# A transformer of six layers on eight cores: the order of all five engines' work placed anew

## What was changed

Every engine's list of the loop is put in another order; the operations and their number are the same. On TensorE the attention product of the first half follows the scores of the second half at once, the v projection of the first half comes after the k projection, that of the second half is placed around a transposition, the mask and scores of the first half come after the q projection of the second half, and the output projection of the first half stands between two pieces of the hidden rows. On VectorE the steps of the two inverse roots are spread among other work, the attention sum comes before the last root steps, a rotation stands between the subtraction of the maximum and the sum of the probabilities, and the norms and the normalising move. On ScalarE the scaled rows move from the beginning of the turn of unit i - 4 to near the end of that of unit i - 3, and both copies of the transposed probabilities come before the rows of X are split. On GpSimd the rotation sums and one weight split move. Root step 0 waits for the sums of k and then for those of q, and of the row root's steps only the first waits for the variance. The lags 65 and 115 of `finish` place it after all turns, as 7 and 104 did.

```diff
@@ -542,28 +542,25 @@
 
             spin(p_f, ident[:], 14)
             first_rows(1)
-            for i in range(UNITS + 7):
+            for i in range(UNITS + 65):
                 if i == 2:
                     spin(p_f, ident[:], 8)
                 for u in at(i, 2):
                     probs_transposed(CPU * u)
+                for u in at(i, 3):
+                    centred_rows(u)
+                for u in at(i, 2):
                     mask(CPU * u + 1)
-                for u in last_units(i, 7):
-                    finish(u)
-                for u in at(i, 2):
                     scores(CPU * u + 1)
-                for u in at(i, 1):
-                    project_high(CPU * u, 2)
-                for u in at(i, 3):
-                    centred_rows(u)
+                    attend(CPU * u)
                 if i == 1:
                     spin(p_f, ident[:], 10)
                 for u in at(i, 0):
                     project_high(CPU * u, 1)
-                for u in at(i, 1):
+                    project_low(CPU * u, 1)
+                for u in at(i, 1):
+                    project_high(CPU * u, 2)
                     project_low(CPU * u, 2)
-                for u in at(i, 0):
-                    project_low(CPU * u, 1)
                 if i == 1:
                     spin(p_f, ident[:], 5)
                 for u in at(i, 1):
@@ -573,11 +570,9 @@
                     project_low(CPU * u, 0)
                 for u in at(i, 1):
                     transposes(CPU * u, 0)
-                    mask(CPU * u)
-                for u in at(i, 2):
-                    attend(CPU * u)
-                for u in at(i, 1):
+                    project_high(CPU * u + 1, 2)
                     transposes(CPU * u + 1, 1)
+                    project_low(CPU * u + 1, 2)
                 if i == 0:
                     spin(p_f, ident[:], 5)
                 for u in at(i, 0):
@@ -585,27 +580,29 @@
                     project_low(CPU * u + 1, 1)
                 for u in at(i, 2):
                     probs_transposed(CPU * u + 1)
-                for u in at(i, 1):
-                    scores(CPU * u)
-                    project_high(CPU * u + 1, 2)
                 for u in at(i, 3):
                     rows_back(u)
-                for u in at(i, 1):
-                    project_low(CPU * u + 1, 2)
                 for u in at(i, 0):
                     project_high(CPU * u + 1, 0)
                     project_low(CPU * u + 1, 0)
+                for u in last_units(i, 65):
+                    finish(u)
+                for u in at(i, 1):
+                    mask(CPU * u)
+                    scores(CPU * u)
                 for u in at(i, 2):
                     attend(CPU * u + 1)
                 for u in at(i, 3):
                     hidden(u, 0)
+                for u in at(i, 2):
+                    out_projection(u, 0)
+                for u in at(i, 3):
                     hidden(u, 1)
                 for u in at(i, 1):
                     transposes(CPU * u + 1, 0)
                 for u in at(i, 3):
                     hidden(u, 2)
                 for u in at(i, 2):
-                    out_projection(u, 0)
                     out_projection(u, 1)
                 for u in at(i, 3):
                     ffn_out(u, 0)
@@ -772,8 +769,8 @@
                     wait(dve, W.root_step, STEPS * u + k - (k == 7))
                     if k == 0:
                         wait(dve, W.centred, min(CPU * u + CENTRED_BEFORE, CLOCKS))
+                        wait(dve, W.ssq_k, CPU * u + CPU)
                         wait(dve, W.ssq_q, CPU * u + CPU)
-                        wait(dve, W.ssq_k, CPU * u + CPU)
                         ins = v.tensor_scalar(s, ssq[:, u % 2, 0:width], 1e-24, ROOT_SCALE, ALU.max, ALU.mult)
                     elif k == STEPS - 1:
                         wait(dve, W.norm_q, CPU * (u - 1))
@@ -794,7 +791,8 @@
 
                 s, y, a, z, b, r = (one[:, u % 2, :] for one in (row_s, row_y, row_a, row_z, row_b, row_r))
                 for k in range(first, last):
-                    wait(dve, W.var_in, u + 1)
+                    if k == 1:
+                        wait(dve, W.var_in, u + 1)
                     wait(dve, W.row_step, ROW_STEPS * u + k - 1)
                     if k == 1:
                         ins = v.tensor_scalar(y.bitcast(I32), s.bitcast(I32), -0.5, MAGIC, ALU.mult, ALU.add)
@@ -880,75 +878,76 @@
                 v.tensor_tensor(x_tok[:, k, :], x_tok[:, k, :], p_q[:, 128 * k:128 * k + 128], ALU.add
                                 ).then_inc(W.fin_add, 1)
 
-            for i in range(UNITS + 104):
+            for i in range(UNITS + 115):
                 for u in at(i, 2):
                     softmax_inverse(CPU * u)
                 for u in at(i, 1):
                     root(u, 2, 3)
                     rotate_cos(CPU * u + 1, 1)
-                    root(u, 3, 6)
+                    root(u, 3, 5)
                 for u in at(i, 4):
                     gate(u, 0)
                 for u in at(i, 1):
-                    root(u, 7, 8)
-                    root(u, 6, 7)
+                    root(u, 5, 6)
                 for u in at(i, 4):
                     gate(u, 1)
+                for u in at(i, 1):
+                    root(u, 7, 8)
+                for u in at(i, 4):
                     gate(u, 2)
+                for u in at(i, 1):
+                    root(u, 6, 7)
+                for u in at(i, 3):
+                    add_attention(u, 0)
+                    add_attention(u, 1)
                 for u in at(i, 1):
                     root(u, 8, STEPS)
                     rotate_cos(CPU * u + 1, 0)
-                for u in at(i, 3):
-                    add_attention(u, 0)
-                    add_attention(u, 1)
                 for u in at(i, 4):
                     add_ffn(u, 1)
                     add_ffn(u, 0)
+                for u in at(i, 2):
+                    softmax_top(CPU * u + 1)
+                for u in at(i, 0):
+                    split_later_rows(u)
+                for u in at(i, 3):
+                    variance(u)
+                for u in at(i, 2):
+                    softmax_centre(CPU * u + 1)
+                for u in at(i, 3):
+                    row_root(u, 1, 2)
                 for u in at(i, 1):
                     rotate_sin(CPU * u + 1, 0)
-                for u in at(i, 2):
-                    softmax_top(CPU * u + 1)
-                for u in at(i, 0):
-                    split_later_rows(u)
-                for u in at(i, 2):
-                    softmax_centre(CPU * u + 1)
+                for u in at(i, 3):
+                    row_root(u, 2, 3)
+                for u in at(i, 2):
                     softmax_total(CPU * u + 1)
                     softmax_inverse(CPU * u + 1)
                 for u in at(i, 3):
-                    variance(u)
+                    row_root(u, 3, 5)
+                for u in at(i, 0):
+                    rotate_cos(CPU * u, 1)
+                for u in at(i, 3):
+                    row_root(u, 5, 6)
                 for u in at(i, 0):
                     rotate_sin(CPU * u, 1)
                 for u in at(i, 3):
-                    row_root(u, 1, 2)
-                for u in at(i, 0):
-                    rotate_cos(CPU * u, 1)
-                for u in at(i, 3):
-                    row_root(u, 2, 4)
-                for u in at(i, 0):
+                    row_root(u, 6, ROW_STEPS + 1)
+                for u in at(i, 0):
+                    rotate_sin(CPU * u, 0)
                     rotate_cos(CPU * u, 0)
-                for u in last_units(i, 104):
+                    norms(CPU * u, 1)
+                    norms(CPU * u, 0)
+                    norms(CPU * u + 1, 1)
+                for u in last_units(i, 115):
                     finish(u)
                 for u in at(i, 3):
-                    row_root(u, 4, 5)
-                for u in at(i, 0):
-                    rotate_sin(CPU * u, 0)
-                for u in at(i, 3):
-                    row_root(u, 5, 6)
-                for u in at(i, 0):
-                    norms(CPU * u, 0)
-                for u in at(i, 3):
-                    row_root(u, 6, ROW_STEPS + 1)
-                for u in at(i, 0):
-                    norms(CPU * u, 1)
+                    normalise(u)
+                for u in at(i, 0):
                     rotate_sin(CPU * u + 1, 1)
                 for u in at(i, 1):
                     softmax_top(CPU * u)
-                for u in at(i, 0):
-                    norms(CPU * u + 1, 1)
-                for u in at(i, 1):
                     softmax_centre(CPU * u)
-                for u in at(i, 3):
-                    normalise(u)
                 for u in at(i, 0):
                     norms(CPU * u + 1, 0)
                     root(u, 0, 1)
@@ -1127,43 +1126,45 @@
             for i in range(UNITS + 4):
                 for u in at(i, 1):
```

(95 more changed lines are left out.)

## What the kernel has to compute

```python
x = x + attn(_layernorm(x), w_q, b_q, w_k, b_k)          # causal, values are the rows themselves
x = x + ffn(_layernorm(x), ...)
# inside ffn:
for i in range(DEPTH):                                    # 6
    x = attn_layer(shift_tokens(x), Wqkv[i], q_scale[i], k_scale[i], Wo[i]) + x
    x = ffn_layer(shift_tokens(x), ln_g[i], ln_b[i], W1[i], b1[i], W2[i], b2[i]) + x

def attn_layer(x, Wqkv, qs, ksc, Wo):
    q, k, v = jnp.split(x @ Wqkv, 3, -1)                  # then (b, 16, n, 64)
    q, k = l2norm(q) * qs, l2norm(k) * ksc
    q = q * cos * scale + rotate_half(q) * sin * scale
    k = k * cos / scale + rotate_half(k) * sin / scale
    return local_attention(q, k, v).reshape(b, n, INNER) @ Wo

def local_attention(q, k, v):                             # w = 32, bk2 and bv2: own window and the one before
    sim = jnp.einsum('bhwie,bhwje->bhwij', bq, bk2) * QK_SCALE
    attn = jax.nn.softmax(jnp.where(mask, -jnp.finfo(sim.dtype).max, sim), -1)
    return jnp.einsum('bhwij,bhwje->bhwie', attn, bv2).reshape(b, h, n, d)

def ffn_layer(x, g, bln, W1, b1, W2, b2):
    xn = (x - mu) / jnp.sqrt(var + 1e-05) * g + bln
    a, gate = jnp.split(xn @ W1 + b1, 2, -1)
    return a * jax.nn.gelu(gate, approximate=False) @ W2 + b2
```

## The kernel as it stood

| | |
|---|---|
| median of 3 runs | 479.61 us (479.18 to 518.32) |
| profiled execution | 480.11 us, span of its slowest core 478.2 us |
| all cores | 475.5 to 478.2 us |
| TensorE busy | 446.1 us, 93% |
| VectorE busy | 408.0 us, 85% |
| ScalarE busy | 392.8 us, 82% |
| GpSimd busy | 327.3 us, 68% |
| one unit, from the last root step at 258.39 us to the next at 275.78 us | 17.39 us |

### Profiler output for the unedited kernel

One profiled execution on the slowest core, in us unless ns is written; L12 is line 12 of the kernel. 1 busy time (PEld: TensorE's weight loads), 2 busy tenths in 40 slices (PEclk: granted clock), 3 DMA queues, 4 the chain that ended last, 5 costly groups with the idle time before them and its releaser, 6 DMA issues.

```text
span 478.2 us, 15062 instructions; the slowest of 8 cores (475.5 to 478.2 us)
## 1 busy us (share of the span) xinstructions
PE 446.1 (93%) x5290; PEld 374.4 (78%) x5290; DVE 408.0 (85%) x1172; ACT 392.8 (82%) x775; POOL 327.3 (68%) x299
## 2 busy tenths in 40 slices
PE   8888989999999999999999999999999999999766
PEld 7776768888788788788788888878878878877654
DVE  3778889989989989899999998998998999997532
ACT  3636769989999989999989999989999898898740
POOL 5457987856887867887777887776986756747100
PEclk9999999999999999999999999999999999999985
DMA  6722001062001071101161100261100400110000
GB/s 153 203 89 87 25 25 34 23 205 85 23 26 34 24 241 48 39 11 35 45 221 47 47 18 19 71 214 29 45 19 19 135 27 9 46 36 20 29 0 23
DMA packets 20406, 30.24 MB, mean 63 GB/s; under 512 B 2158, under 2 KB 12396, under 8 KB 19692
## 3 DMA queue, kind: packets, MB, share of 16 engines
q1 hardware_dynamic: 19532, 27.70, 18.6%
q10 hardware_dynamic: 800, 1.57, 1.2%
HBM read 18.00 MB, written 0.26 MB: 38 GB/s over the span
## 4 chain that ended last, share of the span: by engine, by line
DVE 34%; issue 22%; POOL 19%; ACT 13%; PE 9%; DVEq 1%; DMA 1%; POOLq 0%; ACTq 0%
POOL rotated L1227 7%; DVE ssq L746 6%; POOL w_lo L1201 6%; POOL rotated L1241 5%; DVE probs L824 3%; DVE top L817 3%; ACT squares L1046 3%; DVE turned L739 3%; ACT L1080 2%; DVE rotated L727 2%; ACT pt L967 2%; POOL probs L1231 2%; ACT qbd L967 2%; DVE X L868 1%; DVE hid L859 1%
## 5 line engine op out<-in xcount | busy, mean ns | idle before, releaser
L1227 POOL TENSOR_TENSOR rotated<-rotated,turned 128x512 f32<-128x512 f32 x96 | 121.1, 1283 | 6.0 <-DVE rotated L727 6.0
L1231 POOL TENSOR_TENSOR probs<-probs,total 128x512 f32<-128x512 f32 x48 | 50.1, 1043 | 99.7 <-DVE total L836 99.7
L1241 POOL TENSOR_TENSOR rotated<-rotated,root_y 128x512 f32<-128x512 f32 x96 | 98.3, 1045 | 6.0 <-DVE root_y L781 5.8
L388 PE MATMUL bank<-w_lo,xs_hi 128*128 128x512 f32 x144 | 67.5, 469 | 2.5 <-DVE rotated L727 1.0
L465 PEld LDWEIGHTS bank<-pt,vring 128*64 128x64 f32 x1536 | 53.7, 139 | 18.9 <-ACT pt L967 16.2
L739 DVE TENSOR_TENSOR turned<-bank,tab 128x512 f32<-128x512 f32 x96 | 65.4, 682 | 2.3 <-ACT squares L1046 2.0
L727 DVE TENSOR_TENSOR rotated<-bank,tab 128x512 f32<-128x512 f32 x96 | 65.9, 689 | 1.2 <-ACT squares L1046 0.9
L746 DVE TENSOR_REDUCE ssq<-squares 128x8 f32<-128x512 f32 x96 | 64.6, 676 | 0.5 <-ACT squares L1046 0.3
L967 ACT ACTIVATE pt<-bank 64x512 f32<-64x512 f32 x96 | 56.6, 590 | 9.7 <-PE bank L447 8.1
L465 PE MATMUL bank<-pt,vring 128*64 128x64 f32 x1536 | 57.3, 227 | 7.0 <-ACT pt L967 7.0
L1046 ACT ACTIVATE squares<-bank 128x512 f32<-128x512 f32 x96 | 57.4, 598 | 6.9 <-PE bank L395 6.6
(11 more groups left out here) (122 smaller groups left out, 894.3 us busy)
## 6 DMA issues: line engine op xcount, KB each, us to landing
vring<-vring SPq DMA_DIRECT2D x48, 192.0 KB, 2.6
raw<-in_wqkv SPq DMA_DIRECT2D x5, 1536.0 KB, 9.8
wo<-in_wo SPq DMA_DIRECT2D x6, 512.0 KB, 6.7
w<-in_w SPq DMA_DIRECT2D x6, 341.0 KB
raw<-in_wqkv ACTq DMA_DIRECT2D x2, 768.0 KB, 9.1
vring<-vring SPq DMA_DIRECT2D x24, 64.0 KB, 2.3
qks<-in_qks SPq DMA_DIRECT2D x6, 128.0 KB, 2.8
w<-in_w SPq DMA_DIRECT2D x6, 128.0 KB
```

What stands on the lines that cost most here:

```text
L388: mm(dst[:], xh, w_lo[:, buf, cols], start=True, stop=False)
L1227: gp.tensor_tensor(x, x, turned[:, n % 2, s, :], ALU.add).then_inc((W.add_q, W.add_k)[s], 1)
L1241: gp.tensor_tensor(x, x, root_y[:, u % 2, first:first + HPC].unsqueeze(2).to_broadcast([128, HPC, DH]), ALU.mult).then_inc((W.norm_q, W.no ...
```

## Timing with the edit

The kernel needs nearly the same time, 0.24% less.

The kernel after takes 478.01 us (median of 20 runs) against 479.29 us for the kernel before (20 runs): ratio 0.9976, 95% interval 0.9968 to 0.9983. It is 0.24% faster, 1.3 us, where 9 to 10 us were forecast. The ratio is taken over the runs in the chip's usual state; two of the 20 before (506.95 and 518.32 us) and one after (487.74) were in a slower one. The span of its slowest core is 476.4 us (before 478.2).

A forecast was written before the change was run, and what follows sets the result against it. VectorE alone needs about 16.4 us a unit, but waits for TensorE's scores: 10.85 plus 5.85 makes 16.7, raised to about 17.0. Saving 0.4 us over 24 units gives 9 to 10 us: likeliest 470.5 us, 462 to 481.

The forecast's parts named there:

- the wait for the exponential: On VectorE, the sum of the second half's probabilities waits 0.84 us for the exponential; most of this was to go.
- ScalarE's row scaling: On ScalarE, the row scaling, moved late, was no longer to wait for the row root; no separate size given.
- Small gains at the root steps and at the later wait for the sums of q: On VectorE, spread root steps and the later wait for q were to give back perhaps 0.1 us more.
- the term for VectorE: VectorE's own work in a steady unit: alone it would need about 16.4 us.
- From the last root step to the first half's maximum: VectorE's stretch between these two points was to fall from 11.03 us to about 10.6 us.
- the rest of the unit: On VectorE, from the first half's maximum to the next last root step: 6.36 us before, about 5.85 left.
- busy share of 97%: TensorE's modelled busy share in the steady stretch, said to allow about 16.9 us a unit at best.
- The sum came to 16.7 us: Steady unit: 10.85 us to the first half's maximum and 5.85 after it, before frictions and TensorE's own fill.
- frictions: Allowance, together with TensorE's own fill, that raised the steady unit from 16.7 to about 17.0 us.
- the term for TensorE: TensorE, with two more products before the first half's scores end, was to finish them some 10.85 us from the root step.
- The way to the slower side: Waits of 0.4 us more at second-half scores and at attend: unit 17.8 us, kernel 489 us; slower had chance 0.11.

## Looking back

### Why the prediction missed the size of the gain

**The main cause.** The kernel went from 479.29 to 478.01 us, where 470.5 us were forecast. The new order does take the wait for the exponential from VectorE (0.84 us a unit). It spends that gain on a collision with GpSimd. The subtraction that makes the low part of the rows (X minus its high part, both in SBUF) now starts about 1.0 us before the end of the third of GpSimd's norms (three multiplications of q and k by the inverse roots), where it started 0.23 us before it. In both orders it ends 0.14 to 0.15 us behind that norm, so it takes 1.127 us in place of 0.379. This text calls that the hold. With the operation made one with a single SBUF input, in the same place and beside the same norms (the value of the low part is left out), it took 0.28 us and the kernel 462.3 us in place of 478.0; with the subtraction kept and moved one place later, and nothing else, 465.4 us. The same one-input form in the old order gained 2.4 us. So what was lost of the gain is this hold, and runs show it. That it is GpSimd that holds rests on the ends in four orders and on the one-input form, which is not held; no run moved or left out a norm.

The Trainium skill says of this, on the page "SBUF — State Buffer", section "Who interferes with whom", that a VectorE instruction with two SBUF inputs contends with a GpSimd instruction that reads SBUF, and one with at most one SBUF input outside the two-port modes does not. The trace agrees: in the steady stretch the two-input form ends 0.14 to 0.16 us behind the norm in each of the four orders, and the one-input form takes 0.28 us with a norm in progress.

**The chain that the hold makes.** The last step of the inverse root releases GpSimd's norms; 3.32 us after it began (257.49 to 260.81) they end, then the subtraction ends, and only then can VectorE take the maximum away from the scores, ScalarE form the exponentials and VectorE sum them. The rotation placed between the subtraction of the maximum and the sum was meant to fill the wait for the exponential. It does, but as it no longer stands ahead of the rows' subtraction, that one starts earlier and is held that much longer. With this rotation alone put back ahead of the maximum the subtraction was 0.36 us shorter and a wait of 0.33 us for the exponential came back, at 17.42 us a unit and 477.15 us in all.

**Point by point.**

- The wait of the sum of the probabilities for the exponential was to go: right. 13.4 us in 16 units before, none after.
- ScalarE's row scaling was to stop waiting for the row root: right; its 0.35 to 1.04 us of idle time in each unit (8.7 us in 16) are gone. What that was worth by itself was not tried.
- Small gains at the root steps and at the later wait for the sums of q, 0.1 us together: in part seen. The gap between the last sum of q and root step 0 went from 0.20 to 0.13 us.
- The step that failed is the term for VectorE. It was counted as the sum of its operations by their lengths in the old order, and the subtraction went in as 0.38 us. That length already ended at the norm's end; in another place beside the same norm it was 1.13. These 0.75 us cover the distance between the forecast and the measured unit, and more: 17.0 forecast, 17.46 measured, 16.72 with the hold away.
- From the last root step to the first half's maximum VectorE was to need 10.6 us. Measured 11.43 after (257.49 to 268.92), of which 0.76 are the hold, and 10.56 with the one-input form (249.37 to 259.93). The count of the other work was right; the rest of the unit took 6.03 us in both, for which 5.85 was said.
- TensorE was to be the next limit: it would end the first half's scores 10.85 us after the root step, VectorE would wait a few tenths for them, and its busy share of 97% would allow 16.9 us a unit at best. Wrong: the scores ended at 11.10 us with the hold and at 10.23 without, each time 0.33 us before VectorE took the maximum. With two matmuls of the v projection left out in every unit the unit stayed at 17.46 us, and without the hold it stayed at 16.72 us with them and without them. A unit of 16.72 is below what the 97% was said to allow. The share counts modelled ends, and it fell by only a third of the time of the matmuls left out.
- The sum came to 16.7 us before 0.3 us were added for frictions, and a unit with the hold away took 16.72. That nearness is luck in part: the term for TensorE was too high by some 0.3 us against VectorE's 10.56, the rest of the unit 0.18 too low.
- The way to the slower side was 0.4 us more at each of two places, VectorE waiting for the second half's scores and TensorE for the copies ahead of the attention product. It came to 0.14 us before the maximum (X ends at 259.06, the maximum starts at 259.20) and to 0.1 us a unit at the attention product (TensorE's weight loads waited 1.7 us for the copies in 16 units).
- The 1.3 us that were gained are no part of the gain forecast: the steady unit is 0.04 us longer than before on the mean of 19. On the slowest core of the kernel before one subtraction near the beginning was held for 2.42 us, which the kernel after does not show; from the third unit's last root step to the fourth's it took 19.44 us there and 17.46 after. The trace of the kernel before thus had the warning in it: the same instruction 0.38 us long in the steady stretch, and 1.17 to 2.43 us long at 66.5 to 67.4 us, where it starts with the third norm.

What sets the unit at 16.72 us once the hold is away was not tried. The trace of the run with the one-input form lists only 1.2 us of waits of VectorE for another engine from 110 to 390 us, so VectorE's own list is the likely limit.

### What to carry to other kernels

Before moving an operation of VectorE, ask whether it reads two SBUF tensors and which GpSimd instruction runs at its new place: if its end in the old trace sits right behind the end of a GpSimd instruction, its recorded length is no cost that can be moved. A busy time that grows with the same instructions (here 15.3 us on VectorE) can be a wait in disguise; groups by form show it in one line. Look at the longest of a group and not at its mean alone: one outlier in the old trace (2.42 us among lengths of 0.38) showed what another place would cost. Where a wait is filled by work taken from ahead of such an operation, check that the operation does not start earlier into the collision; one place later was worth 12.6 us here.

### What the runs showed of the hardware

- A hold is written into the length of the instruction, not into the idle time before it. The subtraction took 379, 416, 776 and 1142 ns in four orders (medians from 110 to 390 us), begun 0.23, 0.27, 0.64 and 1.00 us before the end of the norms, with no idle time in front of it. How long it takes with GpSimd at rest was not measured.
- The end of the held instruction, not its start, is tied to the other engine: 0.14 to 0.16 us behind the end of the norms in all four orders.
- What holds is the GpSimd instruction in progress and not the row of three. Once in the kernel before, early on, the subtraction began at 52.14 us, in the second norm, which ends at 52.32. It ended at 52.47, 0.15 us behind it, and the third norm, recorded from 52.28, ran on to 53.37:

```profile
52.14 0.33 DVE L708 TENSOR_TENSOR xs_lo<-X,xs_hi 128x128 fp32r<-128x128 f32 x1
```

```profile
51.28 1.04 POOL L1241 TENSOR_TENSOR rotated<-rotated,root_y 128x512 f32<-128x512 f32 x1
52.28 1.09 POOL L1241 TENSOR_TENSOR rotated<-rotated,root_y 128x512 f32<-128x512 f32 x1
```

- In the run with the subtraction one place later a further GpSimd operation stood right behind the norms (recorded from 271.22 us), and the subtraction, begun at 271.00, still ended at 271.42: the waiting VectorE instruction came in ahead of it. That is not always so. At 67.36 us in the kernel before, on three of eight cores, the subtraction came behind the next GpSimd operation as well and took 2.37 to 2.43 us; on the other five it took 1.17 to 1.20. What decides between the two the traces do not show.
- TensorE's modelled busy time fell by 0.64 us of 70 when about 1.9 us of matmul work (0.47 us in each of four units) were left out.
